# Turning the exp tile e in the first propagate stage: transposing DMAs from SyncE's queue in place of TensorE transposes

## The chip, the cores and the metric

The kernel runs on one core of one Trainium2 chip. The metric is the device time of one execution in microseconds (us). TensorE is called PE, VectorE DVE, ScalarE ACT, GpSimd POOL and SyncE SP. SP only issues DMAs here.

## What is computed

The kernel computes four stacked graph layers on 2048 nodes with 512 features. The stage in question belongs to the first step of the first layer. With h = relu(layernorm(x)) it computes

```
Q = Xa @ W1 ; K = Xa @ W3 ; logits = Q @ W2 @ K.T          # 2048 x 2048
keep, in each row, the largest entries until their softmax mass reaches 0.9
A  = softmax(logits with the rest at -inf, axis=1)
Xf = R @ Xf        # R = (S + I) / its row sums, S is adj
Xa = A @ Xa
```

Here Xf = Xa = h at the start. The three later layers and the second step lie in `stage_second` and `stage_tail`.

## The kernel before

`stage_front` holds the stage. The 2048 rows are cut into T = 16 tiles of 128 rows, and two tiles make a pair: G = 8 pairs. Every fp32 operand of a product is split into a high and a low fp16 part, and a product is three matmuls (high·high, high·low, low·high, lines 171 to 173).

For each tile t the stage does the following. PE makes a row block of logits (`logits_of`, L1429 and L1430) in the first half of PSUM (`ps_l`, printed as n_all). DVE takes its maximum and samples (`peak`), ACT makes the exponentials e (`exponential`, L963) in SBUF (`e`, four buffers, part of `room`). POOL guesses a threshold for a pair (`guess`, `density`, `leave_room`, L986 to L1127). DVE masks e below it (`cut_below`, L1146), gathers candidates (`gather_top`, L1152), sorts them (`sort_rounds`) and finally cuts e (`cut_e`, L1228, which counts up the semaphore `cut`). A product with A needs e turned: e[rows, columns] becomes et[columns, rows]. Before the change PE turns it in fp32 with 16 transposes per tile (`turn_e`, L1442) into `ps_l`; ACT casts the high part from there to `et` (`e_split`, L1558) and DVE subtracts the low part (`low_e`, L1781), in four chunks of 512. `attend(t)` is the product of et with xa (48 matmuls). `rows(t, half)` is the same for R, from `panel`, with 26 and 24 matmuls. `finish(t)` turns the result of attend (eight short transposes, L182).

For R, SP loads a turned panel of adj (`raw_panel`, L1354) and a row block of adj (`adj_row`, L1351). ACT casts the panel (`panel_split`, L1566), DVE makes its low part (`low_panel`, L1797, semaphore `panel_low`), and SP stores it (L1355). SP also stores the split result of rows (L1358) and loads `hu` (L1360), which `sum_r` (L1788) adds.

The order of the work on each engine is written out by hand, as loops over pairs p. In loop p, with t = 2p, PE runs: turn_e(t-2), rows(t, 0), finish(t-3), turn_e(t-1), rows(t, 1), logits(t+2), attend(t-2), logits(t+3), attend(t-1), rows(t+1, 0), finish(t-2), rows(t+1, 1). DVE runs sum_r(t-1), low_panel(t+1), the low parts, cut_below(p), peak(t+2), gather, sum_r(t), low_panel(t+2), gather, peak(t+3), sort, cut_e twice. All of SP's DMAs go through one queue in the order in which SP issues them, and an issue waits on semaphores in line.

Of the kernel before, what the change touches and what calls it, by code (L numbers as in the profile page):

```python
# [6 lines left out]
P = 128  # L7
N = 2048
D = 512
T = N // P  # L10
G = T // 2
DC = D // P
DA = 64
# [915 lines left out]
class Search:  # L929
# [4 lines left out]
    def __init__(self, m, s, ctx, e, ps_l):  # L934
# [7 lines left out]
        self.below = sb("below", [P, 2, N])  # L942
# [198 lines left out]
    def cut_below(self, dve, p):  # L1141
        par = p % self.E
        dve.wait_ge(self.searched, p + 1)
        for b in range(2):
            i = (2 * p + b) % (2 * self.E)
            dve.scalar_tensor_tensor(out=self.below[:, b], in0=self.e[:, i], scalar=self.val["t"][:, par, b:b + 1], in1=self.e[:, i],  # L1146
                                     op0=ALU.is_lt, op1=ALU.mult, accum_out=self.val["under"][:, par, b:b + 1])

    def gather_top(self, dve, b):
        dve.drain()  # L1150
        for g in range(self.segs):
            dve.max(self.cand[:, b, g], self.below[:, b, g * self.width:min(N, (g + 1) * self.width)])  # L1152
# [83 lines left out]
def stage_front(nc, m, a, x_view):  # L1236
# [5 lines left out]
    with ExitStack() as ctx:  # L1242
# [11 lines left out]
        split = {k: u10[:, i].rearrange("p (b a) n -> p b a n", b=2) for i, k in enumerate("ra")}  # L1254
        h = sb("h", [P, 2, D])
        out32 = {k: h[:, i] for i, k in enumerate("ra")}
        turned = sb("turned", [P, 2, 8 * P], F16)
        raw13 = turned[:, 0].bitcast(F32).rearrange("p (i c n) -> p i c n", i=2, c=DC)
        raw2 = sb("raw2", [P, 1, P])
        qs, hu = sb("qs", [P, 2, P], F16), sb("hu", [P, 2, D])  # L1260
        stats, moments, parts = sb("stats", [P, 2, 6]), sb("moments", [P, 2, 2]), sb("parts", [P, 2, 4])
        row_sum = sb("row_sum", [P, 2, 2])
        everything = m.ps("n_all", [P, 8 * 512], F32, ctx)
# [24 lines left out]
        turned_e, e_high, e_low = sem("turned_e"), sem("e_high"), sem("e_low")  # L1288
# [4 lines left out]
        turned_stored = [sem(f"turned_stored{b}") for b in range(2)]  # L1293
# [9 lines left out]
        with nc.Block() as block:  # L1303
            @block.sync
            def _(sp):
                def load_weight(i):
# [33 lines left out]
                for t in range(T):  # L1340
                    b = t % 2
                    if t == 2:
# [13 lines left out]
                    if t >= 2:  # L1356
                        sp.wait_ge(low["r"], t - 1)
                        sp.dma_start(m.nat[B1][t - 2], split["r"][:, b]).then_inc(r_stored[b], 16)  # L1358
                        sp.wait_ge(r_summed, t - 1)
                        sp.dma_start(hu[:, b], m.hu[t]).then_inc(hu_loaded[b], 16)  # L1360
                sp.wait_ge(row_summed, T)
                for c in range(2):
                    for b in range(2):
                        sp.wait_ge(turned_stored[b], 32 * (c + 1))
                    sp.dma_start(m.xt[:, 4 * c:4 * c + 4].rearrange("p t k n -> p t (k n)"),
                                 m.turned[XA1, 4 * c:4 * c + 4].rearrange("t p n -> p t n")).then_inc(xt_loaded, 16)
                for t in (T - 2, T - 1):
                    sp.wait_ge(low["r"], t + 1)
                    sp.dma_start(m.nat[B1][t], split["r"][:, t % 2]).then_inc(r_stored[t % 2], 16)
# [6 lines left out]
            def _(pe):  # L1376
# [41 lines left out]
                def logits_of(t):  # L1418
# [6 lines left out]
                    if t >= 4:  # L1425
                        pe.wait_ge(e_low, 4 * ((t & ~1) - 2))
# [6 lines left out]
                def turn_e(t):  # L1433

                    pe.wait_ge(sel.cut, t + 1)
                    pe.wait_ge(sel.e_made, min(T, (t & ~1) + 4))
                    for c in range(4):
                        if t % 2:
                            pe.wait_ge(e_low, 4 * (t - 1) + c + 1)
                        for j in range(4):  # L1440
                            k = 4 * c + j
                            last = pe.transpose(ps_l[:, k * P:(k + 1) * P], e[:, t % 4, k * P:(k + 1) * P], m.ident32[:, :])  # L1442
                        last.then_inc(turned_e, 1)

                def attend(t):
# [4 lines left out]
                    for c in range(4):  # L1450
                        pe.wait_ge(e_low, 4 * t + c + 1)
                        pairs = [((et[:, b, 0, j], et[:, b, 1, j]), (xa[:, j, 0], xa[:, j, 1])) for j in range(4 * c, 4 * c + 4)]
                        last = product(pe, ps_a, pairs, start=c == 0, stop=c == 3)
                    last.then_inc(a_ready, 1)
# [3111 lines left out]
```

## Time and profile before

| | us |
|---|---|
| median of 3 runs | 1527.36 (1525.95 to 1530.25) |
| the profiled execution | 1531.5 |
| its span in the trace | 1527.2 |
| PE busy in the span | 1401.0 (92%) |
| DVE, ACT, POOL busy | 1131.0, 644.6, 580.4 |
| the 16 DMA engines, 185 to 570 us | 40% by SP's queue, 2.5% by ACT's |

The span runs from the first to the last instruction. The loop over pairs lies between 193.8 us and 552.5 us of the span, and the stage's last instruction of PE at 581 us. PE busy is time in which a matmul is in flight. A queue's share is the time that its packets took over 16 engines' time.

### The profile page before, as it was taken

The numbers are of one execution on the slowest core, as the hardware profiler recorded it, in microseconds if no ns is written. First come the engines' busy times: TensorE is split into PE (matmuls) and PEld (weight loads), VectorE is DVE, ScalarE is ACT, GpSimd is POOL, SyncE is SP. The second block draws the span as 40 slices with busy tenths as digits, with TensorE's granted clock in tenths as the row PEclk, the third lists the DMA queues.
The fourth block names the chain that finished last, engine by engine and source line by source line (L and its number), as shares of the span: only waits on it lengthen the run. The fifth ranks groups of instructions, "written<-read, shape, count | busy, mean of one in ns | idle before, by whom it ended". The sixth has DMA issues, their size and how long they took to land. (4 is left out here: it accounts for less than half of the span.)

```text
span 1527.2 us, 21878 instructions
## 1 busy us (share of the span) xinstructions
PE 1401.0 (92%) x7355; PEld 698.5 (46%) x7355; DVE 1131.0 (74%) x2955; ACT 644.6 (42%) x932; POOL 580.4 (38%) x1304
## 2 busy tenths in 40 slices
PE   5778989999999998899999999999998999995586
PEld 3553445445544443344445444544543444442442
DVE  4555668888889842459999999989756666767794
ACT  4553443444344222583764675452444122222233
POOL 2223304313431300164267666862441323322881
PEclk9999999999999999999999999999999999998798
DMA  4322855353535306012111211132440443331661
GB/s 147 97 98 82 288 195 186 125 177 134 183 128 173 118 21 252 31 49 106 59 45 70 97 56 69 70 138 98 146 185 10 164 152 132 148 136 55 181 203 57
DMA packets 54569, 185.59 MB, mean 122 GB/s; under 512 B 7090, under 2 KB 7090, under 8 KB 41524
## 3 DMA queue, kind: packets, MB, share of 16 engines
q1 hardware_dynamic: 42644, 156.36, 28.9%
q0 software_dynamic: 3840, 12.98, 3.0%
q10 hardware_dynamic: 7968, 14.81, 2.6%
q8 instruction: 59, 0.97, 0.3%
q14 instruction: 58, 0.48, 0.1%
HBM read 136.29 MB, written 47.84 MB: 121 GB/s over the span
## 5 line engine op out<-in xcount | busy, mean ns | idle before, releaser
L986 POOL TENSOR_SCALAR p_table<-p_table 128x2 f32<-128x2 f32 x16 | 14.3, 894 | 307.0 <-ACT room L963 306.3
L1152 DVE MAX8 p_cand<-p_below 128x8 f32<-128x64 f32 (+1 forms) x832 | 121.4, 225 | 2.8
L171 PE MATMUL l_all<-room,panel 128*128 128x512 f16 x256 | 97.7, 382 | 4.5 <-PEq L96 4.5
L171 PE MATMUL n_all<-xa,room 128*128 128x512 f16 x256 | 97.0, 379 | 1.6 <-ACT n_h L1584 1.6
L172 PE MATMUL l_all<-room,panel 128*128 128x512 f16 x256 | 97.7, 382 | 0.0
L173 PE MATMUL l_all<-room,panel 128*128 128x512 f16 x256 | 97.5, 381 | 0.0
L171 PE MATMUL n_all<-xv,panel 128*128 128x512 f16 x256 | 97.5, 381 | 0.0
L172 PE MATMUL n_all<-xv,panel 128*128 128x512 f16 x256 | 97.3, 380 | 0.0
L173 PE MATMUL n_all<-xv,panel 128*128 128x512 f16 x256 | 97.3, 380 | 0.0
L172 PE MATMUL n_all<-xa,room 128*128 128x512 f16 x256 | 97.0, 379 | 0.0
L173 PE MATMUL n_all<-xa,room 128*128 128x512 f16 x256 | 97.0, 379 | 0.0
L171 PE MATMUL p_out_r<-p_xb,panel 128*128 128x512 f16 x256 | 97.0, 379 | 0.0
L172 PE MATMUL p_out_r<-p_xb,panel 128*128 128x512 f16 x256 | 97.0, 379 | 0.0
L173 PE MATMUL p_out_r<-p_xb,panel 128*128 128x512 f16 x256 | 97.0, 379 | 0.0
L171 PE MATMUL p_out_a<-xa,room 128*128 128x512 f16 x256 | 97.0, 379 | 0.0
L172 PE MATMUL p_out_a<-xa,room 128*128 128x512 f16 x256 | 97.0, 379 | 0.0
L173 PE MATMUL p_out_a<-xa,room 128*128 128x512 f16 x256 | 97.0, 379 | 0.0
L963 ACT ACTIVATE room<-n_all,p_table 128x2048 f32<-128x2048 f32 x16 | 31.5, 1968 | 119.8 <-DVE p_table L1138 119.8
L2248 ACT CAST room<-p_logits 128x512 f16<-128x512 f32 x64 | 32.9, 599 | 115.1 <-PE p_logits L2123 115.1
L1146 DVE SCALAR_TENSOR_TENSOR p_below<-room,p_table 128x2048 f32<-128x2048 f32 x32 | 73.9, 2348 | 7.1 <-POOL p_table L1127 6.9
L1172 DVE MAX8 p_top<-p_cand 128x8 f32<-128x256 f32 (+1 forms) x208 | 70.4, 379 | 6.4 <-issue 0.4
L2264 ACT ACTIVATE p_unused<-room,p_table 128x2048 f16<-128x2048 f32 x32 | 64.1, 2002 | 7.8 <-POOL p_table L1093 5.8
(406 smaller groups left out, 3699.0 us busy)
## 6 DMA issues: line engine op xcount, KB each, us to landing
panel<-panels SPq DMA_DIRECT2D x32, 1024.0 KB, 4.8
room<-in_adj SPq DMA_DIRECT2D x20, 1024.0 KB, 7.5
room<-in_adj_panels SPq DMA_DIRECT2D x16, 1024.0 KB, 6.4
panels<-panel SPq DMA_DIRECT2D x16, 1024.0 KB, 9.2
near<-in_adj SPq DMA_DIRECT2D x8, 1024.0 KB, 6.9
table<-l_row ACTq DMA_DIRECT2D x16, 264.0 KB, 2.1
panel<-in_x SPq DMA_DIRECT2D x16, 256.0 KB, 3.7
hu<-n_hu ACTq DMA_DIRECT2D x16, 256.0 KB, 2.3
```

The source lines that it names most:

```text
L171: pe.matmul(out, ah, bh, start=start and i == 0, stop=False)
L172: pe.matmul(out, ah, bl, start=False, stop=False)
L173: last = pe.matmul(out, al, bh, start=False, stop=stop and i == n - 1)
L963: act.activation(self.e[:, t % (2 * self.E)], self.ps_l[:, :], ACT.Exp, bias=self.val["neg_max"][:, par, b:b + 1], scale=L, accum_out=self ...
L986: pool.tensor_scalar(v["goal"], v["total"], P_TOP, None, ALU.mult)
L1146: dve.scalar_tensor_tensor(out=self.below[:, b], in0=self.e[:, i], scalar=self.val["t"][:, par, b:b + 1], in1=self.e[:, i], op0=ALU.is_lt, ...
L1152: dve.max(self.cand[:, b, g], self.below[:, b, g * self.width:min(N, (g + 1) * self.width)])
L1172: dve.max(self.top[:, b, eight], self.cand[:, b].rearrange("p g k -> p (g k)"))
L2248: act.copy(et[:, t % 2, 0, 4 * c:4 * c + 4].rearrange("p j n -> p (j n)"), ps_l[:, chunk(c)]).then_inc(e_high, 1)
L2264: act.activation(unused[:, :], source, ACT.Relu, bias=bias, scale=1.0, accum_out=sel.val["over"][:, p % 3, b:b + 1]).then_inc(sel.probed, 1)
```

## The change

The edits, all in `stage_front` and `Search` for the first stage:

- ACT casts e in its own layout, from SBUF, once per tile: `high_e(t)` writes `eh[:, b, 0]` (128 x 2048), after `cut` and after the transposing DMA that last read this buffer. Both tiles of a pair stand at the head of ACT's loop, ahead of high_r and panel_split.
- POOL subtracts the low part: `low_e(t)` writes `eh[:, b, 1]`. In POOL's loop the two low_e of pair p-2 stand ahead of guess(p), and so behind guess(p-1).
- SP turns both parts with one transposing DMA per tile, `turn_e(t)`: 128 x 4096 fp16 (1024 KB) from `eh` to `et`. It waits for low_e(t) and for attend(t-2). The DMAs for t-4 and t-3 stand at the head of SP's step t, for even t from 4 on.
- PE has no turn_e. attend(t) is one run of 48 matmuls that waits for `e_turned`. logits(t) wait for POOL's low_e(t-4).
- DVE has no low_e. `below` has one buffer in place of two, so cut_below runs tile by tile, each ahead of its own gather, with the second peak ahead of the second gather.
- `turned` and `split_a` have one buffer each. ACT's second copy in take_a(t) waits for finish(t-1) on PE.

```diff
@@ SyncE
+                def turn_e(t):
+                    b = t % 2
+                    sp.wait_ge(e_low, t + 1)
+                    wait(sp, a_ready, t - 1)
+                    sp.dma_start_transpose(et[:, b].rearrange("p a j n -> p (a j) n"),
+                                            eh[:, b].rearrange("p a n -> p (a n)")).then_inc(e_turned[b], 16)
...
                 for t in range(T):
                     b = t % 2
+                    if t > 2 and b == 0:
+                        turn_e(t - 4)
+                        turn_e(t - 3)
...
+                turn_e(T - 4)
+                turn_e(T - 3)
                 sp.wait_ge(row_summed, T)
...
                 for t in (T - 2, T - 1):
+                    turn_e(t)
@@ TensorE
-                    if t >= 4:
-                        pe.wait_ge(e_low, 4 * ((t & ~1) - 2))
+                    wait(pe, e_low, t - 3)
...
+                    pe.wait_ge(e_turned[b], 16 * (t // 2 + 1))
+                    pairs = [((et[:, b, 0, j], et[:, b, 1, j]), (xa[:, j, 0], xa[:, j, 1])) for j in range(T)]
+                    product(pe, ps_a, pairs).then_inc(a_ready, 1)
...
-                    turn_e(t - 2)
                     rows(t, 0)
@@ ScalarE
+                def high_e(t):
+                    act.wait_ge(sel.cut, t + 1)
+                    wait(act, e_turned[t % 2], 16 * (t // 2))
+                    act.copy(eh[:, t % 2, 0], e[:, t % 4]).then_inc(e_high, 1)
...
-                    wait(act, turn_ready, t - 1)
-                    act.copy(split["a"][:, b, 0], out32["a"]).then_inc(high["a"], 1)
+                    wait(act, turn_ready, t)
+                    act.copy(split_a[:, 0], out32["a"]).then_inc(high["a"], 1)
...
                     if p:
-                        for c in range(4):
-                            e_split(t - 2, c)
+                        high_e(t - 2)
+                        high_e(t - 1)
                         high_r(t - 1)
                         panel_split(t + 1)
@@ GpSimd
+                def low_e(t):
+                    pool.wait_ge(e_high, t + 1)
+                    pool.tensor_tensor(eh[:, t % 2, 1], e[:, t % 4], eh[:, t % 2, 0], ALU.subtract).then_inc(e_low, 1)
+
                 sel.begin(pool)
...
+                for p in range(G + 2):
+                    if p > 1:
+                        low_e(2 * p - 4)
+                        low_e(2 * p - 3)
+                    if p < G:
+                        sel.guess(pool, p)
@@ VectorE
-                    low_e(t - 2)
-                    low_out("r", t - 1)
-                    low_e(t - 1)
-                    sel.cut_below(dve, p)
+                    low_r(t - 1)
+                    sel.cut_below(dve, p, (0,))
...
-                    sel.gather_top(dve, 1)
+                    dve.drain()
+                    sel.cut_below(dve, p, (1,))
                     if ahead:
                         sel.peak(dve, q + 1)
-                    low_out("r", t)
-                    low_out("a", t - 2)
+                    sel.gather_top(dve, 1)
+                    low_r(t)
+                    low_a(t - 2)
```

Below is how instructions stand on the engines, from the built programs; a number behind a name counts buffers or semaphores. SP's queue, one pair of the loop, before (`room<-in_adj_panels` is the raw panel, `panels<-panel` the store of the split panel, `nat<-n_u` the store of the split result of rows):

```order
L1351 DMA room<-in_adj 128x2048 [waits n_row_summed_60]
L1354 DMA room<-in_adj_panels 128x2048 [waits n_panel_low_59]
L1355 DMA panels<-panel 128x4096
L1358 DMA nat<-n_u_22 128x1024 [waits n_r_low_73]
L1360 DMA n_hu<-hu 128x512 [waits n_r_summed_68]
L1351 DMA room<-in_adj 128x2048 [waits n_row_summed_60]
L1354 DMA room<-in_adj_panels 128x2048 [waits n_panel_low_59]
```

The same stretch of the changed kernel:

```order
L1364 DMA room<-in_adj 128x2048 [waits n_row_summed_60]
L1367 DMA room<-in_adj_panels 128x2048 [waits n_panel_low_59]
L1368 DMA panels<-panel 128x4096
L1371 DMA nat<-n_u_22 128x1024 [waits n_r_low_74]
L1373 DMA n_hu<-hu 128x512 [waits n_r_summed_69]
L1313 DMA_TRANSPOSE room<-n_eh 128x32x128 [waits n_a_ready_70,n_e_low_63] x2
L1364 DMA room<-in_adj 128x2048 [waits n_row_summed_60]
L1367 DMA room<-in_adj_panels 128x2048 [waits n_panel_low_59]
```

The two transposing DMAs stand behind the five transfers of the step before them, and ahead of the next row block of adj.

ACT at the head of its loop, before (`room<-n_all` is e_split, `panel<-room` panel_split):

```order
L1594 COPY n_turned<-n_all 128x512 [waits n_turn_ready_65,n_turned_stored0_77]
L1596 DMA turned<-n_turned 128x1024 [waits n_turn_read_66]
L1558 CAST room<-n_all 128x512 [waits n_a_ready_69,n_turned_e_62]
L1558 CAST room<-n_all 128x512 [waits n_turned_e_62] x3
L1577 CAST n_u_22<-n_h 128x512 [waits n_r_stored1_76,n_r_summed_68]
L1566 CAST panel<-room 128x2048 [waits n_panel_stored1_57,n_r_ready_67,n_raw_loaded_54]
L1594 COPY n_turned<-n_all 128x512 [waits n_turn_ready_65,n_turned_stored1_78]
L1596 DMA turned<-n_turned 128x1024 [waits n_turn_read_66]
```

And in the changed kernel:

```order
L1587 COPY n_u_22<-n_all 128x512 [waits n_turn_ready_66,n_turned_stored_78]
L1589 DMA turned<-n_u_22 128x1024 [waits n_turn_read_67]
L1553 CAST n_eh<-room 128x2048 [waits n_e_turned0_64,p0_cut_10]
L1553 CAST n_eh<-room 128x2048 [waits n_e_turned1_65,p0_cut_10]
L1571 CAST n_u_22<-n_h 128x512 [waits n_r_stored1_77,n_r_summed_69]
L1560 CAST panel<-room 128x2048 [waits n_panel_stored1_57,n_r_ready_68,n_raw_loaded_54]
```

The casts of e of both tiles now stand together ahead of panel_split, and wait for `cut` in place of PE's transposes.

POOL between two guesses, as a piece of the difference (L1127 is the last instruction of one guess, L986 the first of the next):

```order
 L1125 TENSOR_SCALAR p_table<-p_table 128x2 [waits p0_guessing_6]
 L1127 TENSOR_TENSOR p_table<-p_table 128x2 [waits p0_guessing_6]
+L1693 TENSOR_TENSOR n_eh<-room,n_eh 128x2048 [waits n_e_high_62] x2
 L986 TENSOR_SCALAR p_table<-p_table 128x2 [waits p0_kept_inv_11,p0_moment_5,p0_e_made_4]
 L987 TENSOR_SCALAR p_table<-p_table 128x2
```

The two subtractions stand between one pair's guess and the next.

## Rows read from the trace of the kernel before

**Rows 1.** Busy by stretch: PE, PEld, DVE, ACT, POOL; then clock, DMA share, GB/s

```profile
240.00:300.00 60.00, 59.89 (x310) 29.59 (x309) 52.29 (x137) 22.11 (x29) 24.02 (x62) 1.00 0.46 154
...
480.00:540.00 60.00, 59.11 (x299) 28.77 (x298) 51.67 (x162) 17.02 (x24) 16.35 (x41) 1.00 0.34 119
```

**Rows 2.** PE's groups by line, 185 to 570 us: busy us, mean ns | idle

```profile
L1442 PE MATMUL n_all<-ident,room 128*128 128x128 f32 x256 | 35.3, 287 | 6.0 <-DVE room L1781 5.6
```

**Rows 3.** Timeline of PE: start us, length us, line, operation, [idle before]

```profile
193.80 0.38 PE L1463 MATMUL n_all<-xv,ident 128*128 128x512 f16 x1
...
251.25 0.38 PE L1463 MATMUL n_all<-xv,ident 128*128 128x512 f16 x1
...
402.30 1.91 PE L1442 MATMUL n_all<-ident,room 128*128 128x128 f32 x16
...
404.04 0.38 PE L1463 MATMUL n_all<-xv,ident 128*128 128x512 f16 x1
...
409.66 0.61 PE L182 MATMUL n_all<-ident,n_u 128*128 128x128 f16 x8
...
505.92 0.38 PE L1463 MATMUL n_all<-xv,ident 128*128 128x512 f16 x1
...
552.54 1.91 PE L1442 MATMUL n_all<-ident,room 128*128 128x128 f32 x16
...
554.73 2.26 PE L1442 MATMUL n_all<-ident,room 128*128 128x128 f32 x16
```

**Rows 4.** Timeline of DVE, one pair of the loop

```profile
404.26 0.75 DVE L1788 SCALAR_TENSOR_TENSOR n_h<-n_all,inv_row,n_hu 128x512 f32<-128x512 f32 x1
...
407.49 2.29 DVE L1797 TENSOR_TENSOR panel<-room,panel 128x2048 f16<-128x2048 f32 x1 [2.48 <-ACT panel L1566]
...
432.67 3.42 DVE L1152 MAX8 p_cand<-p_below 128x8 f32<-128x103 f32 x20
436.01 2.27 DVE L1133 TENSOR_REDUCE p_table<-n_all 128x1 f32<-128x2048 f32 x1
...
441.07 0.16 DVE L1160 TENSOR_TENSOR check<-p_table 128x2 f32<-128x2 f32 x1
...
448.95 2.35 DVE L1228 SCALAR_TENSOR_TENSOR room<-room,check 128x2048 f32<-128x2048 f32 x1
...
454.96 0.75 DVE L1788 SCALAR_TENSOR_TENSOR n_h<-n_all,inv_row,n_hu 128x512 f32<-128x512 f32 x1
```

**Rows 5.** Timeline of ACT, the same pair

```profile
405.57 1.89 ACT L1566 CAST panel<-room 128x2048 f16<-128x2048 f32 x1
...
439.83 1.97 ACT L963 ACTIVATE room<-n_all,p_table 128x2048 f32<-128x2048 f32 x1 [8.30 <-DVE p_table L1138]
```

**Rows 6.** Timeline of POOL, first and last of 41 in a guess; then a group

```profile
441.97 0.22 POOL L986 TENSOR_SCALAR p_table<-p_table 128x2 f32<-128x2 f32 x1 [31.83 <-ACT room L963]
...
461.09 0.19 POOL L1127 TENSOR_TENSOR p_table<-p_table 128x2 f32<-128x2 f32 x1
...
L1696 POOL TENSOR_TENSOR xa<-n_h,xa 128x512 f16<-128x512 f32 x16 | 18.4, 1153 | 11.5 <-ACT xa L1530 11.5
```

**Rows 7.** Timeline of SP's issues, the hu load behind the panel store

```profile
413.19 0.70 SPq L1360 DMA_DIRECT2D n_hu<-hu  x1
```

**Rows 8.** DMA issues in 413.1:414 and 389:392: KB each, us to landing

```profile
n_hu<-hu SPq DMA_DIRECT2D x1, 256.0 KB, 7.3
...
nat<-n_u SPq DMA_DIRECT2D x1, 256.0 KB, 2.0
```

**Rows 9.** By stretch again, PE to POOL, clock, DMA share, GB/s: SP's queue full

```profile
418.00:420.00 2.00, 2.00 (x11) 0.89 (x10) 1.88 (x3) 0.00 (x0) 0.00 (x0) 1.00 1.05 413
```

**Rows 10.** DMA packets in the one us from 4 to 5

```profile
DMA packets 623, 0.27 MB, mean 268 GB/s; under 512 B 558, under 2 KB 558, under 8 KB 623
```

**Rows 11.** PE after its longest wait of the loop: timeline, then by stretch

```profile
204.58 1.73 PE L1442 MATMUL n_all<-ident,room 128*128 128x128 f32 x7 [5.00 <-DVE room L1781]
...
208.00:210.00 2.00, 2.00 (x8) 0.74 (x6) 1.84 (x4) 1.74 (x2) 0.00 (x0) 0.54 0.87 299
```

More of the change, by code:

```diff
@@ L941, in __init__ @@
         self.width = -(-N // segs)
-        self.below = sb("below", [P, 2, N])
+        self.below = sb("below", [P, 1 if self.first else 2, N])
         self.cand = sb("cand", [P, 2, segs, 8])
@@ L1139, in peak, with cut_below @@
                           ALU.mult, ALU.add).then_inc(self.max_done, 1)
-    def cut_below(self, dve, p):
+    def cut_below(self, dve, p, tiles=(0, 1)):
         par = p % self.E
         dve.wait_ge(self.searched, p + 1)
-        for b in range(2):
+        for b in tiles:
             i = (2 * p + b) % (2 * self.E)
-            dve.scalar_tensor_tensor(out=self.below[:, b], in0=self.e[:, i], scalar=self.val["t"][:, par, b:b + 1], in1=self.e[:, i],
+            dve.scalar_tensor_tensor(out=self.below[:, 0 if self.first else b], in0=self.e[:, i], scalar=self.val["t"][:, par, b:b + 1], in1=self.e[:, i],
                                      op0=ALU.is_lt, op1=ALU.mult, accum_out=self.val["under"][:, par, b:b + 1])
@@ L1151, in gather_top @@
         for g in range(self.segs):
-            dve.max(self.cand[:, b, g], self.below[:, b, g * self.width:min(N, (g + 1) * self.width)])
+            dve.max(self.cand[:, b, g], self.below[:, 0 if self.first else b, g * self.width:min(N, (g + 1) * self.width)])
     def sort_begin(self, dve, p):
@@ L1253, in stage_front @@
         u10 = sb("u10", [P, 2, DC, D], F16)
-        split = {k: u10[:, i].rearrange("p (b a) n -> p b a n", b=2) for i, k in enumerate("ra")}
+        split_r, split_a = u10[:, 0].rearrange("p (b a) n -> p b a n", b=2), u10[:, 1, 0:2]
+        turned = u10[:, 1, 2:4].rearrange("p a n -> p (a n)")
         h = sb("h", [P, 2, D])
         out32 = {k: h[:, i] for i, k in enumerate("ra")}
-        turned = sb("turned", [P, 2, 8 * P], F16)
-        raw13 = turned[:, 0].bitcast(F32).rearrange("p (i c n) -> p i c n", i=2, c=DC)
-        raw2 = sb("raw2", [P, 1, P])
+        spare = panel[:, 1].rearrange("p a j n -> p (a j n)").bitcast(F32)
+        raw13 = spare[:, 0:2 * DC * DA].rearrange("p (i c n) -> p i c n", i=2, c=DC)
+        raw2 = spare[:, 2 * DC * DA:2 * DC * DA + P].rearrange("p (c n) -> p c n", c=1)
         qs, hu = sb("qs", [P, 2, P], F16), sb("hu", [P, 2, D])
@@ L1292, in stage_front @@
         r_stored = [sem(f"r_stored{b}") for b in range(2)]
-        turned_stored = [sem(f"turned_stored{b}") for b in range(2)]
+        turned_stored = sem("turned_stored")
         xt_loaded = sem("xt_loaded")
@@ L1652, in _ @@
                         finish(t - 3)
-                    if p:
-                        for c in range(4):
-                            e_split(t - 1, c)
                     if p < G - 1:
@@ L1681, in _ @@
                 finish(T - 1)
-                for b in range(2):
-                    act.wait_ge(turned_stored[b], 16 * G)
+                act.wait_ge(turned_stored, 16 * T)
             @block.gpsimd
@@ L1880, in _ @@
                 sum_r(T - 1)
-                low_e(T - 2)
-                low_out("r", T - 1)
-                low_e(T - 1)
-                low_out("a", T - 2)
-                low_out("a", T - 1)
+                low_r(T - 1)
+                low_a(T - 2)
+                low_a(T - 1)
 def x1_at(m, t):
```

82 lines of the change are left out of this document (26 added, 56 removed).

## The prediction

> **What bounds the kernel now.** I read the busy time by stretch first. From 240 to 540 us PE is busy for 59.1 to 59.9 of every 60 us, at the full clock, and DVE for about 52 [rows 1]. So PE sets the pace of the loop. The timeline of PE gives the pace of a pair: rows(t, 0) starts at 251.25 for the second pair and at 505.92 for the seventh, so five pairs take 254.67, or 50.9 each. The first pair took 57.45 (193.80 to 251.25), the last one 46.6, from 505.92 to the turn_e at 552.54 [rows 3]. A matmul of 512 columns costs 0.216 us of pace: 26 of them lie between 404.04 and 409.66 [rows 3]. So rows costs 10.8 us a tile, attend 10.4 (48 matmuls), logits 1.7.
>
> DVE is nearly as full. Its pair in the trace runs from one sum_r at 404.26 to the next at 454.96, 50.7 us, and the one idle stretch in its rows is the wait for ACT's cast of the panel, 2.48 us [rows 4]. Its groups outside the rows leave another such wait and little else. Both engines lose something by the change, so the loop can only get shorter if the new chain through ACT, POOL and the DMA queue keeps up. That chain is what I cost.
>
> **What goes.** PE loses 256 fp32 transposes [rows 2]. A tile of 16 holds PE from 402.30 to 404.04, 1.7 us, and the other tile of the pair some 2.4 with its waits for DVE (from 410.53) [rows 3]. That is 4.2 us a pair, and leaves PE with 50.9 - 4.2 = 46.7 of its own work. DVE loses two low_e of 2.4 us, at the places behind low_panel, so it keeps 46. If nothing new were waited for, 8 x 4.2 = 34 us would go.
>
> **What the new chain needs.** PE now wants the turned tile for attend(t-2) at 5.6 + 0.5 + 5.2 + 1.7 = 13.0 us after the start of rows(t, 0). Two things stand before the landing.
>
> First POOL. A guess runs from 441.97 to 461.28, 19.3 us, behind ACT's exponential at 439.83 [rows 5, 6]. In the pair of the rows it ends 6.2 us after the next rows(t, 0) at 455.07. Only then comes low_e. Its nearest row is the same subtraction on 128x512, 1.153 us [rows 6], so four times that, 4.6 us a tile. The first low part is thus ready some 11 us into the pair, the second at 16. The casts of ACT (128x2048, 1.89 us, as the panel's [rows 5]) lie beside POOL's guess and cost nothing there; the second one delays panel_split by about 0.3 us, since DVE's last cut_e ends just ahead of it.
>
> Second the queue, and this comes later. The transposing DMAs stand behind raw panel, panel store, r store and hu load, which are issued when low_panel ends. In the trace low_panel ends at 409.7 [rows 4], the hu load is issued at 413.19 [rows 7] and lands 7.3 us on, at 420.5 [rows 8], 10.8 us after low_panel. In between the DMA engines are full, share 1.05 at 413 GB/s [rows 9], so it is work in the queue and not latency. A transfer behind it lands at 10.8 + X, where X is the time that the transposing DMA holds the queue.
>
> **X, the unknown.** No transposing DMA is in the trace. From below: 1024 KB at 413 GB/s is 2.5 us [rows 9]. The transfer moves rows of 128 fp16, 256 bytes, so 4096 pieces. In one us at the start of the kernel 623 packets moved, 558 of them small ones of 256 bytes [rows 10]: 4096 pieces at 558 to 850 a us (the second leaves the 65 large ones their own time) take 4.8 to 7.3 us. I take X = 6, as that row is nearest in kind. From above: if each piece cost several packets of that size, because the writes are scattered over 128 partitions, X goes to four times that, 24. So 2.5 to 24, and I hold 12 for the end of the likely part.
>
> The Trainium skill speaks for the lower end: by "Advanced Engine Details and Errata", section X-Bar Transpose (TRN2), a transposing DMA is as fast as a regular one, which would make X 2.5 and the time 1565, the second rival below. Its page "VectorE: DVE Perf Modes", section The three transpose paths, has 1309 ns for one 128x128 block of two-byte elements by DMA; 32 blocks one after another would be an estimate of 42 us for X, and the sum below would end near 2060. No row of this trace shows either.
>
> **The cycle.** With the landing late, the loop closes through it. From the end of logits(t+3) on PE: DVE does peak, low_r and low_a (436.01 to 441.07, 5.1), gather (432.67 to 436.01, 3.3), sort (441.07 to 448.95, 7.9), both cut_e up to sum_r (448.95 to 454.96, 6.0), sum_r to low_panel (404.26 to 407.49, 3.2, plus the 0.3) and low_panel (2.2): 28.0 [rows 4]. Then 10.8 + X to the landing, 10.4 for attend(t-2), 1.7 for logits(t+3). That is 50.9 + X, 56.9 at X = 6. PE then stands idle for some 10 us in each pair. After its one long wait in the loop, 5.00 us, the granted clock was at the lower level (1.2 GHz), 0.54 of full between 208 and 210 us [rows 11]; so from 204.58 to about 209.8, 5.2 us, work ran at half speed, a loss of 2.6. I add it: 59.5 a pair against 50.9, so +8.6. The second tile's DMA lands X later, while attend(t-2) runs, and is hidden up to X = 12. The row block of adj behind both is needed at 40 us into the pair and is hidden too.
>
> **The sum.**
> - Five middle pairs: 5 x 8.6 = +43.
> - First pair: it already holds the wait of 5.00 and its slow clock [rows 11]; +4.
> - Last pair: no raw panel in the queue, 2.5 less; the landing is at 20.6 into the pair (6.3 + 8.3 + 6) against 11.3 wanted, 9.3, with 2.6 for the clock, less the turn_e between (2.2) and a wait of about 1: +8.7.
> - Tail: before, attend(14) starts 4.5 us after rows end (552.54 to 556.99 [rows 3]). Now ACT's casts of tile 14 end about 1 us before that point, POOL needs 4.6, then issue 0.3, the 2.0 us to landing of a transfer alone in the queue [rows 8], and X: 11.6. That is +7.1, and 2.6 for the clock: +9.7.
>
> Together +65 us. The profiled execution took 1531.5, 4.1 above the median of 1527.4; I put the change on the median: 1593. Set-up, the second stage and the tail are the same instructions; the buffers that moved (raw13, raw2, turned) lie in room that is free then, and cost nothing unless a wait appears there that I don't see.
>
> **The rivals.**
> - *Nothing of the queue stands before the transposes* (faster). If the engines of the DMA take them beside the stores, or low_panel comes earlier, only POOL's chain is left: peak and exponential 6.0 (436.01 to 441.97 [rows 4, 6]), guess 19.3, low_e 4.6, issue and latency 2.3, X, attend and logits 12.1: 44.3 + X. At X = 2.5 this is 46.8, PE's own work, with no idle PE and no slow clock: 4.1 less in seven pairs, and the tail +4, so -25, on the median 1502. It decides at X = 6.6, less if the clock falls. The full queue from 410 to 422 us [rows 9] speaks against it. 8 in 100.
> - *As fast as a plain transfer*, X = 2.5, queue in front: each of the eight places 3.5 less, 65 - 28 = +37, 1565. 20 in 100. If the clock also holds, 2.6 less in seven places, 1546; 7 in 100.
> - *Slow transposes.* X = 12 gives +6 in eight places, 1641. Beyond 12 the second tile rules, and a pair is 38.5 + 2X + 2.6 (low_panel's end to landing 10.8 + 2X, attend 10.4, rows 11.3, sum_r to low_panel's end 6.0): at X = 24, 89 a pair, near 1850. 15 in 100 for X above 12.
>
> **How the numbers follow.** Forecast, X from 4 to 12 with the queue in front and the slow clock: 50 in 100, 1593. The range reaches from the case X = 2.5 with the clock held, 1546, to X = 12, 1641: 1546 to 1642. Outside stay the slow transposes (15) and most of the faster rival (5 of its 8). Faster by over 0.3% has 5 in 100, within 0.3% (about what a measurement of this kernel can tell from no change) 3, slower 92: the first rival gives 8, of which 3 end near no change, at X around 6.
>
> **What would show it.** In the changed profile: PE idle before L171 of attend for even tiles, about 10 us, released by the DMA from eh; nearly none for odd tiles (else X is above 12); the granted clock below 1.00 in every pair; SP's transposing DMA issued about 4 us after low_panel ends, and landing X + 7 later. A pair of 59.5 us. It is wrong if PE waits for POOL's low_e at logits(t+2), if the landing is at 13 us into the pair or before, or if SP's own issue of a transposing DMA takes longer than its transfer, which no row here can bound.

## The result and the profile after

| | before | after |
|---|---|---|
| median of 4 runs, us | 1528.8 (1525.95 to 1532.27) | 1582.51 (1581.95 to 1589.43) |
| the profiled execution | 1531.5 | 1589.43 |
| its span | 1527.2 | 1587.2 |

The ratio is 1.0361, with a 95% interval of 1.0323 to 1.0398. The change costs 53.7 us; the forecast was 65. The profiled execution of after is the slowest of its four, so the traces lie 60 us apart.

The page of after, its busy totals:

```profile
PE 1381.9 (87%) x7099; PEld 670.4 (42%) x7099; DVE 1131.3 (71%) x2891; ACT 642.4 (40%) x884; POOL 651.1 (41%) x1320
```

By stretch, against [rows 1] (PE, PEld, DVE, ACT, POOL busy, then clock, DMA share, GB/s):

```profile
240.00:300.00 60.00, 49.98 (x238) 22.72 (x237) 46.74 (x109) 21.28 (x22) 26.70 (x47) 0.91 0.57 167
430.00:490.00 60.00, 50.13 (x235) 22.64 (x234) 46.15 (x106) 20.53 (x22) 26.27 (x44) 0.91 0.57 167
```

PE is no longer full, 50 of 60 us, and its clock falls in every pair. What it waits for, from 185 to 640 us (total, times, longest):

```profile
PE n_all L171 <- DMA room<-n_eh: 83.7, 8, 14.9
PE n_all L171 <- ACT n_h L1578: 1.6, 2, 0.8
PE n_all L1463 <- DVE panel L1788: 0.3, 1, 0.3
```

So there is one wait, for the transposing DMA, eight times, once a pair: the even tile's. The odd tile's is never waited for. The timeline of PE places it (start, length, [idle before]); L1463 is the start of rows(t, 0), as in [rows 3], and L1443 that of logits(t+3).

```profile
191.76 0.39 PE L1463 MATMUL n_all<-xv,ident 128*128 128x512 f16 x1 [0.27 <-DVE panel L1788]
...
254.67 0.38 PE L1463 MATMUL n_all<-xv,ident 128*128 128x512 f16 x1
...
430.78 0.38 PE L1463 MATMUL n_all<-xv,ident 128*128 128x512 f16 x1
...
453.78 0.59 PE L171 MATMUL n_all<-xa,room 128*128 128x512 f16 x1 [9.87 <-DMA room<-n_eh]
...
466.29 0.38 PE L1443 MATMUL n_all<-k_high,qw 128*128 128x512 f16 x1
...
489.61 0.38 PE L1463 MATMUL n_all<-xv,ident 128*128 128x512 f16 x1
...
548.10 0.38 PE L1463 MATMUL n_all<-xv,ident 128*128 128x512 f16 x1
...
604.67 0.61 PE L182 MATMUL n_all<-ident,n_u 128*128 128x128 f16 x8
...
614.30 0.59 PE L171 MATMUL n_all<-xa,room 128*128 128x512 f16 x1 [9.02 <-DMA room<-n_eh]
...
640.40 0.40 PE L182 MATMUL n_all<-ident,n_u 128*128 128x128 f16 x4 [1.71 <-DVE n_u L1784]
```

The last row has its answer in the trace of before:

```profile
580.82 0.40 PE L182 MATMUL n_all<-ident,n_u 128*128 128x128 f16 x4 [1.71 <-DVE n_u L1793]
```

With these rows and [rows 3] the 59.6 us between the two ends of the stage fall into places:

| | before | after | difference | forecast |
|---|---|---|---|---|
| start of the loop | 193.80 | 191.76 | -2.0 | 0 |
| first pair | 57.45 | 62.91 | +5.5 | +4 |
| five middle pairs | 254.67 | 293.43 | +38.8 | +43 |
| last pair | 46.6 | 56.6 | +10.0 | +8.7 |
| tail of the stage | 28.3 | 35.7 | +7.5 | +9.7 |

A middle pair takes 58.69 us, where 59.5 was forecast. What the even tile's DMA waits for stands in three timelines of the pair from 430.78 on. DVE, and behind it its second peak, where the next turn of the cycle begins:

```profile
435.28 4.20 DVE L1788 TENSOR_TENSOR panel<-room,panel 128x2048 f16<-128x2048 f32 x1 [2.67 <-ACT panel L1560]
439.40 4.56 DVE L1780 TENSOR_TENSOR n_u<-n_h,n_u 128x512 f16<-128x512 f32 x1
443.88 2.34 DVE L1146 SCALAR_TENSOR_TENSOR p_below<-room,p_table 128x2048 f32<-128x2048 f32 x1
...
468.21 2.29 DVE L1133 TENSOR_REDUCE p_table<-n_all 128x1 f32<-128x2048 f32 x1 [6.88 <-PE n_all L1444]
```

POOL, both low_e as one row, and SP's issues:

```profile
433.26 10.15 POOL L1693 TENSOR_TENSOR n_eh<-room,n_eh 128x2048 f16<-128x2048 f32 x2
```

```profile
439.51 0.33 SPq L1367 DMA_DIRECT2D room<-in_adj_panels  x1
439.88 0.43 SPq L1368 DMA_DIRECT2D panels<-panel  x1
443.99 0.34 SPq L1371 DMA_DIRECT2D nat<-n_u  x1
444.38 0.78 SPq L1373 DMA_DIRECT2D n_hu<-hu  x1
445.26 11.27 SPq L1313 DMA_TRANSPOSE room<-n_eh  x2
```

Their time to landing, for those issued from 443.5 to 446 us (KB, then us):

```profile
n_hu<-hu SPq DMA_DIRECT2D x1, 256.0 KB, 5.5
room<-n_eh SPq DMA_TRANSPOSE x1, 8.4
```

Two things are to be seen. The hu load lands at 449.9 and the transposed tile at 453.7, so X, the time behind the queue, is 3.8 us. And low_panel takes 4.20 us, where it took 2.29 [rows 4], and low_r 4.56, which takes 0.69 in e5 below; both lie beside POOL's low_e. The numbers fit a lock that one engine holds for a whole instruction. POOL's first low_e takes 4.1 and ends at 437.3; low_panel, come at 435.28, then needs its 2.3 and ends at 439.4; POOL's second starts there and runs 4.1 to 443.4; low_r then needs its 0.7 and ends at 443.9. So low_panel and low_r grow by 5.8 us together, more than the 4.8 that the two low_e took of DVE's time in the kernel before (2.4 each). The Trainium skill, page "SBUF — State Buffer", section SBUF: two separate sides, states this rule: a DVE instruction with two SBUF inputs and a GpSimd one that reads SBUF take a shared port pair in turn, each for its whole length. The rows agree to 0.2 us. The prediction did not weigh it.

### The profile page after: what moved, and what is told of

Read it like the earlier page. It is cut to its first block and busy times, and to the rows that moved or that the text cites. A ratio compares the mean times of both kernels' runs of the same rounds, so it can differ in the third digit from the quotient of the medians.

```text
span 1587.2 us, 21292 instructions
## 1 busy us (share of the span) xinstructions
PE 1381.9 (87%) x7099; PEld 670.4 (42%) x7099; DVE 1131.3 (71%) x2891; ACT 642.4 (40%) x884; POOL 651.1 (41%) x1320
## 5 line engine op out<-in xcount | busy, mean ns | idle before, releaser
L171 PE MATMUL n_all<-xa,room 128*128 128x512 f16 x256 | 103.8, 406 | 85.3 <-DMA room<-n_eh 83.7
L986 POOL TENSOR_SCALAR p_table<-p_table 128x2 f32<-128x2 f32 x16 | 10.0, 627 | 267.3 <-ACT room L963 266.8
L1693 POOL TENSOR_TENSOR n_eh<-room,n_eh 128x2048 f16<-128x2048 f32 x16 | 77.5, 4868 | 70.7 <-ACT n_eh L1553 70.7
L172 PE MATMUL n_all<-xa,room 128*128 128x512 f16 x256 | 103.4, 404 | 0.0
L173 PE MATMUL n_all<-xa,room 128*128 128x512 f16 x256 | 102.6, 401 | 0.0
L1788 DVE TENSOR_TENSOR panel<-room,panel 128x2048 f16<-128x2048 f32 x16 | 51.0, 3185 | 41.6 <-ACT panel L1560 41.6
L171 PEld LDWEIGHTS n_all<-xa,room 128*128 128x128 f16 x256 | 26.3, 103 | 122.6 <-issue 94.1
```

What stands on the lines that cost most here:

```text
L171: pe.matmul(out, ah, bh, start=start and i == 0, stop=False)
L172: pe.matmul(out, ah, bl, start=False, stop=False)
L173: last = pe.matmul(out, al, bh, start=False, stop=stop and i == n - 1)
L986: pool.tensor_scalar(v["goal"], v["total"], P_TOP, None, ALU.mult)
L1693: pool.tensor_tensor(eh[:, t % 2, 1], e[:, t % 4], eh[:, t % 2, 0], ALU.subtract).then_inc(e_low, 1)
L1788: dve.tensor_tensor(panel[:, t % 2, 1], raw_panel[:, :], panel[:, t % 2, 0], ALU.subtract).then_inc(panel_low, 1)
```

## The experiments

Each is an edit of the changed kernel unless it says otherwise; "wait" is PE's wait for `room<-n_eh` from 185 to 640 us or the end of the stage.

**e5: low parts on DVE.** POOL's low_e goes back to DVE, behind low_panel and low_r.

```diff
@@ VectorE
                     low_panel(t + 1)
+                    low_e(t - 2)
                     low_r(t - 1)
+                    low_e(t - 1)
```

> The changed kernel with the low part of e subtracted by DVE, one 128x2048 instruction per tile behind low_panel and behind low_r, in place of POOL. Theory (in the changed kernel DVE's low_panel at the head of a pair takes 4.20 in place of 2.29 us because POOL's subtraction reads and writes SBUF at the same time, and it lies on the chain to the transposes): low_panel is back at 2.3, 1.9 us less in each pair, the two new subtractions lie in DVE's wait for logits; a pair of about 56.8, time 1569. Rival (low_panel is longer for another reason, such as the DMA traffic): it stays at 4.2 and the time stays at 1583 or rises with DVE's 4.6 us more work a pair.

Measured: 1578.59 (ratio to before 1.0326, 1.0305 to 1.0347). One pair: DVE, SP, the start of attend on PE, and the wait:

```profile
432.71 2.29 DVE L1785 TENSOR_TENSOR panel<-room,panel 128x2048 f16<-128x2048 f32 x1 [2.67 <-ACT panel L1560]
434.92 2.28 DVE L1773 TENSOR_TENSOR n_eh<-room,n_eh 128x2048 f16<-128x2048 f32 x1
437.12 0.69 DVE L1777 TENSOR_TENSOR n_u<-n_h,n_u 128x512 f16<-128x512 f32 x1
```

```profile
438.81 13.60 SPq L1313 DMA_TRANSPOSE room<-n_eh  x2
```

```profile
449.34 0.58 PE L171 MATMUL n_all<-xa,room 128*128 128x512 f16 x1 [7.99 <-DMA room<-n_eh]
```

```profile
PE n_all L171 <- DMA room<-n_eh: 67.4, 8, 10.7
```

Without POOL's subtraction low_panel and low_r are back at 2.29 and 0.69: the contention is shown. But only 4 us come back, where 14 were expected. In the traces a middle pair is 1.4 shorter and not 1.9, as the slow clock behind the wait costs 2.4 a pair in the mean here and 1.9 in the changed kernel; the rest of the gap lies between trace and median. The transposing DMA is issued 3.8 us after low_panel's end at 435.0, not 5.8, and attend starts, as in the changed kernel (439.5 to 453.8), 14.3 us after that end: the DMA only stands in the queue longer. So what counts is when the raw panel enters the queue, and that the queue stands in front.

**e3 and e4: X measured.** In front of the even tile's transposing DMA stands the same one a second time (e3), or a plain copy of the same 1 MB (e4), and SP waits for it.

```diff
@@ SyncE, turn_e
+                    if b == 0:
+                        sp.dma_start_transpose(et[:, b]..., eh[:, b]...).then_inc(first_done, 16)   # e3
+                        sp.dma_start(et[:, b]..., eh[:, b]...).then_inc(first_done, 16)             # e4
+                        sp.wait_ge(first_done, 16 * (t // 2 + 1))
```

> The changed kernel, with the even tile of each pair turned twice: a first transposing DMA of the same 1024 KB to the same place, waited for by SyncE, then the real one. Theory: the landing that PE waits for comes later by one whole transposing DMA alone in the queue, which in the changed kernel takes 6.7 us at least from issue to landing; eight times that is +54, so about 1636. If the landing were not what the loop closes through (rival: DVE's or POOL's own work does), less than 20 us would be added.

> As the run that turns the even tile twice, but the first of the two is a plain copy of the same 1024 KB between the same two places, not transposed (the real transposing DMA overwrites it). Its distance from that run is what transposing costs over copying. Theory (a transposing DMA of 1024 KB holds the queue for 4.8 us, a plain one for about 2.5): landing some 4.7 us later in eight places, +38, about 1620, and 16 under the run with two transposes. Rival (a transposing DMA is as fast as a plain one): the two runs agree within 5 us.

Measured: e3 1642.74, e4 1633.65, so +60 and +51. The first DMA and the pair behind it, e3:

```profile
404.96 6.79 SPq L1315 DMA_TRANSPOSE room<-n_eh  x1
413.77 9.85 SPq L1318 DMA_TRANSPOSE room<-n_eh  x2
```

and e4:

```profile
402.90 0.48 SPq L1315 DMA_DIRECT2D room<-n_eh  x1
409.96 9.80 SPq L1318 DMA_TRANSPOSE room<-n_eh  x2
```

From issue to the next issue the transposing DMA takes 8.8 us here and the plain one 7.1; in the other four middle pairs it is 8.3 to 8.4 against 6.9 to 7.2. So the transposing one costs 1.3 us more as a rule, 1.7 in the pair shown. With little or nothing in front, in the last pair and the tail, it is 6.7 to 6.8 against 4.6 to 4.7, so some 2.1 more. Neither forecast of e4 held: the two runs lie 9 us apart, where 16 or under 5 was expected, and both took longer than forecast (by 7 and 14 us). SP itself is held 4.9 us by a transposing issue with nothing in front of it (9.8 for two), 6.8 by the one behind the queue, and 0.5 by a plain one.

**e1 and e2: the place in the queue.** Both transposing DMAs are issued in SP's odd step: behind the raw panel load, ahead of the stores (e1), or ahead of the wait for low_panel and so ahead of all of it (e2).

```diff
@@ SyncE
-                    if t > 2 and b == 0:
-                        turn_e(t - 4)
-                        turn_e(t - 3)
...
+                    if t > 2 and b == 1:      # e2
+                        turn_e(t - 3)
+                        turn_e(t - 2)
                     sp.wait_ge(panel_low, t + 1)
                     if 2 <= t < T - 1:
                         sp.dma_start(raw_panel[:, :], m.adj_panels[t + 1]).then_inc(raw_loaded, 16)
+                    if t > 2 and b == 1:      # e1
+                        turn_e(t - 3)
+                        turn_e(t - 2)
```

> The changed kernel with one move in SyncE's program: both transposing DMAs of a pair are issued one step earlier, behind the load of the raw panel and ahead of the panel store, the store of the rows result and the hu load (they were behind all of these). Theory (the queue in front of the transposes sets the landing): about 1.5 MB less stands before them, so PE's wait before attend of the even tiles falls from 10 us to 3 or less, a pair from 58.7 to about 51, the granted clock stays up in most pairs, and the time comes to 1530, that of the kernel before. Rival (POOL's chain guess, low_e already sets the landing in the changed kernel): PE's wait stays near 10 us and the time near 1583.

> Edit: both transposing DMAs of a pair are issued in SP's odd step ahead of the wait for low_panel, the raw panel load behind them; POOL still makes both low parts. Theory 1 (the wait of attend is the place in SP's queue, tied to the end of low_panel): with the first transposing DMA issued when POOL's first low part ends, about 7 us into the pair, it lands near 14 us, the wait of the even tile falls from 10 us to about 1, but SP is held about 11 us by the two issues, so the raw panel load leaves some 9 us later and DVE waits 4 to 6 us for the next panel: a pair of 51.5 to 54.5, time 1530 to 1555. Theory 2 (rival: the transposing DMA costs by itself, whatever its place, because it holds the engines of the DMA and slows the other loads): the wait stays above 4 us or others of the same size appear, time 1560 or more.

Measured: e1 1557.25 (1.0197, 1.018 to 1.0214), e2 1542.26 (1.0101, 1.0085 to 1.0118). The waits of e1 and then of e2:

```profile
PE n_all L171 <- DMA room<-n_eh: 50.5, 8, 10.8
```

```profile
PE n_all L171 <- DMA room<-n_eh: 35.7, 8, 9.0
```

In e1 the wait of a middle pair is 5.2 us, half of what it was, and a pair 54.5. That is less than its theory promised (3 or less, 1530): the raw panel, tied to low_panel's end, still stands in front. In e2 the wait is 1.2 to 4.1 and a pair 51.9. SP in one pair of e2, with the DMA traffic of the stretch from 410 to 416 us behind it:

```profile
409.32 10.80 SPq L1313 DMA_TRANSPOSE room<-n_eh  x2
420.17 0.60 SPq L1367 DMA_DIRECT2D room<-in_adj_panels  x1
```

```profile
GB/s 0 0 0 68 222 227 213 208 212 215 222 212 213 224 215 215 222 218 215 217 218 218 218 217 217 220 218 218 218 215 218 218 218 213 183 183 39 0 0 0
...
q1 hardware_dynamic: 4128, 1.05, 91.4%
issues: line engine op xcount, KB each, median us to landing
room<-n_eh SPq DMA_TRANSPOSE x2, 6.7
```

The transposing DMA, alone, lands 6.7 us after its issue, and moves its 1.05 MB at some 217 GB/s, 4.8 us, half of what the queue carries with plain transfers [rows 9], in 4128 packets (4096 would be its 256-byte rows). The wait that is left (landing at 416.0, 16.9 us after rows(t, 0) at 399.12, where 13.0 is wanted) is now POOL's: its guess ends at 405.2, its first low_e 4.1 later. The raw panel, issued 8.8 us late, is hardly missed: DVE's wait for its cast is 2.8 to 3.5 us, 2.5 before. The place in the queue was thus 40 of the 54 us.

But that wait no longer sets the pair. DVE's second peak, which waited 6.88 us for logits in the changed kernel, starts here as soon as DVE has ended its cut:

```profile
433.53 2.29 DVE L1133 TENSOR_REDUCE p_table<-n_all 128x1 f32<-128x2048 f32 x1
```

From 245 to 480 us DVE has no wait above 0.3 us in e2 but those for the panel's casts. So DVE sets the pace, and its sum comes out: 46 of its own by the prediction, and 5.8 lost beside POOL, 51.8.

**e7 and e8: the even tile first.** DVE makes the even tile's low part right behind sum_r, and its transposing DMA goes ahead of low_panel; the odd tile's DMA stays at the head of the next step. The odd low part is POOL's, held until low_panel is done (e7), or DVE's (e8).

```diff
@@ SyncE
                     if t > 2 and b == 0:
-                        turn_e(t - 4)
                         turn_e(t - 3)
...
+                    if t > 2 and b == 1:
+                        turn_e(t - 3)
                     sp.wait_ge(panel_low, t + 1)
@@ VectorE
                     sum_r(t - 1)
+                    low_e(t - 2)
                     low_panel(t + 1)
+                    low_e(t - 1)              # e8
```

> Edit: the low part of the even tile is made by DVE right behind sum_r and its transposing DMA is issued ahead of the wait for low_panel; the low part of the odd tile stays on POOL but waits for low_panel, and its transposing DMA keeps the place behind the hu load. Theory 1 (place in the queue, plus the slow low_panel while POOL subtracts): first landing about 12 us into the pair, no wait of attend above 1 us, low_panel back to 2.3 us, DVE has one low_e (2.4 us) less than in the kernel before; PE needs 46.7 of its own, DVE 48.4 and its wait for the panel's cast, so a pair of 48.5 to 51: time 1505 to 1530, no slower than before. Theory 2 (the transposing DMAs cost by themselves): waits of 4 us or more remain at attend, the raw panel or hu, and the time is 1550 or more.

> Edit: as the run that has the even tile's low part on DVE and its transposing DMA ahead of low_panel, but the odd tile's low part is on DVE too, behind low_panel, so POOL subtracts nothing in the loop. Theory 1: DVE then carries both low parts as before the change, 50.7 us of a pair, and sets the pace: 50.5 to 52 a pair, time 1525 to 1540. If POOL's subtraction beside DVE is what costs in the mixed version, this one is the faster of the two; if not, it is slower by up to 2.4 us a pair, 15 us in all. Theory 2 (the transposing DMAs cost by themselves): 1550 or more.

Measured: e7 1533.92 (1.0048, 1.0032 to 1.0065), e8 1522.80 (0.997, 0.9957 to 0.9983). e7 is 4 us above its range and e8 2 below its own. With the odd low part on POOL the kernel is 11 us slower than with both on DVE. The lock has only moved to the first cut_below, whose two inputs are also in SBUF (e7, then e8):

```profile
449.87 6.15 DVE L1146 SCALAR_TENSOR_TENSOR p_below<-room,p_table 128x2048 f32<-128x2048 f32 x1
```

```profile
449.51 2.35 DVE L1146 SCALAR_TENSOR_TENSOR p_below<-room,p_table 128x2048 f32<-128x2048 f32 x1
```

It loses 3.8 us in each pair, where DVE's own low_e costs 2.3; a middle pair takes 49.7 us in e7 and 48.2 in e8. Most of the rest is in the tail: there DVE's own low_e of tile 14 lies beside POOL's of tile 15 and takes 5.8 us instead of 2.3, and PE waits 12.9 for the turned tile instead of 9.4.

The pair of e8 is shorter than the 50.5 expected, though DVE makes both low parts as before the change. The even one now fills DVE's wait for the panel's cast, 2.48 us in [rows 4]:

```profile
444.50 2.29 DVE L1785 TENSOR_TENSOR panel<-room,panel 128x2048 f16<-128x2048 f32 x1 [0.47 <-ACT panel L1560]
```

**e9 and e11: DVE's order alone, in the kernel before.** e9 has one buffer `below`, cut_below tile by tile, and the second peak ahead of the second gather; e11 leaves the peak where it was.

```diff
@@ VectorE, kernel before
-                    sel.cut_below(dve, p)
+                    sel.cut_below(dve, p, (0,))
...
                         low_panel(t + 2)
-                    sel.gather_top(dve, 1)
+                    dve.drain()
+                    sel.cut_below(dve, p, (1,))
                     if ahead:
                         sel.peak(dve, q + 1)
+                    sel.gather_top(dve, 1)     # e9; in e11 the gather stays ahead of the peak
```

> Edit: the kernel before with one part of the change alone: one buffer `below`, cut_below tile by tile, each ahead of its gather, the second peak ahead of the second gather. The prediction held that this costs nothing: 1528 within 5. Rival: the second peak, which stands ahead of a gather now, or the cut behind the wait for sum_r moves logits and exponentials by 3.3 us and lengthens a pair by 1 to 2: 1535 to 1542.

> Edit: the kernel before with one buffer `below` and cut_below tile by tile, but the second peak behind the second gather as it was. The run with the whole reorder alone took 1548.6, and DVE's peaks there waited 23.2 us for logits instead of 2.5. Theory 1 (the place of the peak is what costs): 1528 within 4 here. Theory 2 (the single buffer costs, because the second cut_below now stands behind sum_r and low_panel and the first gather): 1540 to 1550.

Measured: e9 1548.55 (1.0134, 1.0117 to 1.0151), e11 1553.20 (1.0158, 1.0139 to 1.0177). The theory that it costs nothing failed both times, and both runs lie above the range of its rival too (by 7 and 3 us). This part alone costs 21 to 26 us in the kernel before, and it is the buffer, not the place of the peak. DVE's wait in e11, from 245 to 530 us:

```profile
DVE p_table L1133 <- PE n_all L1430: 19.2, 5, 3.9
```

Before, both cuts stood ahead of the first peak and filled the time until its logits came. With one buffer the second cut has to wait for the first gather, and DVE stands 3.8 us in each pair.

**e10: the peak's place in the changed kernel.** The second gather goes ahead of the second peak.

```diff
@@ VectorE
+                    sel.gather_top(dve, 1)
                     if ahead:
                         sel.peak(dve, q + 1)
-                    sel.gather_top(dve, 1)
```

> Edit: the changed kernel with one line moved back: on DVE the second gather stands ahead of the second peak, as in the kernel before (cut_below still goes tile by tile through one buffer). Theory 1 (DVE's reorder was part of the loss): in the changed kernel DVE waits 6.2 us a pair for the logits that the second peak reads, and the gather of 3.3 us comes only behind it, on the chain that sets the pair; moved ahead it fits into that wait, so each of 6 pairs is 3.3 us shorter and the wait of attend goes from 10 to about 6.6: 1583 - 20 = 1563. Theory 2 (the reorder matters only in the kernel before, since here the chain runs over POOL's guess or the DMA queue): within 5 of 1583.

Measured: 1585.56 (1.0384, 1.0367 to 1.0402), 3 us above the changed kernel with intervals that overlap, so nothing gained. DVE's waits in it, 185 to 640 us:

```profile
DVE p_table L1133 <- PE n_all L1444: 23.2, 6, 6.9
DVE n_h L1775 <- PE n_all L173: 18.9, 7, 3.5
```

The wait for logits falls from 43.7 to 23.2, and a wait of sum_r for PE's rows takes its place (3.5 in the changed kernel). So a second chain lies just under the first: rows end, cast, low_panel, queue, attend, logits, attend, rows. It makes a pair of 58.05, 0.64 under the 58.69.

**e12: the tail of e8.** ACT's casts of tiles 14 and 15 go between the two halves of take_a(13), and DVE's two low parts ahead of sum_r(15).

```diff
@@ ScalarE
-                        take_a(t - 1)
+                        scale_a(t - 1)
+                        if p == G - 1:
+                            high_e(T - 2)
+                            high_e(T - 1)
+                        cast_a(t - 1)
...
-                high_e(T - 2)
-                high_e(T - 1)
@@ VectorE
+                    if p == G - 1:
+                        low_e(T - 2)
+                        low_e(T - 1)
                     low_a(t - 1)
```

> Edit: the version with both low parts on DVE and the even tile's transposing DMA ahead of low_panel, and, in the last pair, ACT's casts of e for tiles 14 and 15 between the two halves of take_a(13) and DVE's two low parts ahead of sum_r(15). There PE waits 9.36 us for the turned tile 14, because the casts stand behind a wait for PE's finish. Theory 1: the casts start about 5 us earlier, at the end of the cuts, the first transposing DMA about 8 us earlier, and the wait falls from 9.4 to about 1: 1522.8 - 8 = 1515, and some 0.8% under the kernel before. Theory 2: the transposing DMA of tile 14 then meets the transfers of the tail, or the engines wait for one another in another place, and less than 3 us come back: 1520 or more.

Measured: 1516.27 (0.9928, 0.9916 to 0.994), so 11 us under the kernel before. PE's wait for the turned tile 14 fell from 9.4 us to 2.4. The wait, and the stretch of the middle pairs, to be set beside [rows 1]:

```profile
PE n_all L171 <- DMA room<-n_eh: 16.6, 7, 5.2
```

```profile
240.00:480.00 240.00, 234.63 (x1135) 107.50 (x1134) 214.12 (x521) 99.33 (x100) 80.58 (x202) 0.99 0.72 204
```

A pair takes 48.3 us. PE is busy for 97.8% of the stretch, and the clock is at 0.99.

**e13: e12 with the gather ahead of the peak** (the edit of e10).

> Edit: the fastest version so far (both low parts on DVE, the even tile's transposing DMA ahead of low_panel, the last pair's casts and low parts early) with the second gather ahead of the second peak. Alone in the changed kernel that place made no difference. Theory 1 (the pair of 48.3 us is set by DVE, which is busy without a gap but for the wait for the panel's cast, so the order of two of its steps shifts nothing): within 4 of 1516. Theory 2 (the chain from the second peak over the exponential and POOL's guess sets the pair, and the gather ahead of the peak puts 3.3 us on it): 6 pairs of +3.3, 1530 to 1536.

Measured: 1520.08 (0.9954, 0.9937 to 0.9972). It is 4 us above e12, with intervals that just touch, and not the 14 or more of its second theory. A middle pair takes 49.1 us, 0.8 more and not 3.3: the chain over the peak does not set the pair.

## Why the prediction was right, and where it missed

**The bound and what goes: right.** Without its wait and slow clock (1.9 us in the mean of the five middle pairs) PE's pair is 58.69 - 10.0 - 1.9 = 46.8, against 46.7 by the working.

**The mechanism: right.** One wait, before attend of the even tile, of 9.9 to 10.0 us in the middle pairs (forecast: about 10), released by the DMA, none for the odd tile. e1 and e2 show that the queue in front of it is the cause.

**The cycle: right in its sum, with two steps wrong that cancel.** From the end of logits(t+3):

| step | forecast | measured |
|---|---|---|
| DVE to low_panel's end | 28.0 | 30.1 (468.2 to 498.3) |
| low_panel's end to landing | 10.8 + 6 = 16.8 | 14.3 |
| attend, with the slow clock | 10.4 + 2.6 | 12.5 (453.78 to 466.29) |
| logits, to DVE's peak | 1.7 | 1.9 (466.29 to 468.21) |
| pair | 59.5 | 58.8 |

The 2.1 too little of the first step and the 2.5 too much of the second nearly cancel. That the pair came so near to its forecast is in part luck.

- *Low_panel at 2.2 was wrong*: 4.2, by POOL's subtraction beside it, shown by e5. The prediction cost every step from rows in which POOL did not subtract beside it, and let DVE "keep 46". What DVE gained by losing its low_e went back in waits for the port.
- *X = 6 was too high*: 3.8 behind the queue, within the range from 2.5 to 24. The row of small packets [rows 10] gave 4.8 as its lower end, and it moved for 4.8 us when it was alone (e2); behind the queue only 3.8 show between the two landings. Why it is less there was not tried. "As fast as a plain transfer" was near, though not exact: e3 and e4 put 1.3 to 1.7 us between the two behind the queue, and 2.1 with little or nothing in front. The Trainium skill, page "Advanced Engine Details and Errata", section X-Bar Transpose (TRN2), has the two equal; the runs differ from it, 8.3 to 8.8 against 6.9 to 7.2 us, and they decide. Its page "VectorE: DVE Perf Modes", section The three transpose paths, has 1309 ns for one block: here 32 blocks in one DMA land in 6.7 us, 0.21 a block, so the product of 42 us was no price of it.

**The clock: right.** The first two stretches behind the wait are at half (1.2 GHz), and the third is nearly back at full:

```profile
454.00:456.00 2.00, 2.00 (x6) 0.74 (x5) 0.11 (x1) 1.86 (x2) 0.00 (x0) 0.50 1.17 218
456.00:458.00 2.00, 2.00 (x7) 0.62 (x6) 1.41 (x1) 0.56 (x1) 0.00 (x0) 0.50 1.29 226
458.00:460.00 2.00, 2.00 (x10) 0.93 (x9) 1.91 (x2) 0.00 (x0) 0.00 (x0) 0.96 0.76 262
```

Attend takes 12.5 instead of 10.4, a loss of 2.1; in the five middle pairs the loss is 1.3 to 2.9 (forecast 2.6).

**POOL.** Its guess ended 2.5 us into the pair and not 6.2, and the two low_e took 10.15 and not 9.2, with 2.1 of that spent waiting for DVE. The low parts were ready at 6.5 and 12.6, not at 11 and 16. The queue hid that, as forecast; in e2 it is what PE waits for.

**The first rival, nothing of the queue in front,** was tested by e2. Its chain of 44.3 + X, with X about 4.8 and 2.1 for the clock, gives 51.2; a pair of e2 takes 51.9. That is near by chance. DVE waits for no logits in e2, so the pair is set by DVE's own work and the 5.8 us that it loses beside POOL, which the rival did not have. And "no slow clock" needs the wait to be gone: it is still 1.2 to 4.1 us.

**The signs that it named.** The transposing DMA was issued 5.8 us after low_panel's end and not about 4, since the store of rows ahead of it waits for low_r, and landed 8.4 later and not X + 7 = 13. One sign of being wrong, SP's issue taking longer than the transfer, came about: SP is held 4.9 us alone and 11.3 by the two behind the queue, against 4.8 and 3.8 for the transfer. It did no harm, as the row block of adj that SP issues next was waited for by no engine in the middle pairs.

**What was not costed.** DVE's new order and the single `below` were passed over without a term. Alone in the kernel before they cost 21 to 26 us (e9, e11). In the changed kernel the place of the peak costs nothing (e10). The single buffer was not tried there by itself; in the trace its second cut_below ends 6.9 us before DVE's next peak can start (468.21), so it delays nothing that PE waits for. Whether a second buffer would make e12 faster was not tried. The sum was not hurt, but that was the cover of a worse wait.

**The total.** +53.7 against +65. In the traces, where the parts can be told apart, it is +59.6: the middle pairs are 4.2 under forecast, the tail 2.2 under, the start 2.0 under, the first and last pair 2.8 over. The tail's forecast has a slip of 0.3: its terms give 11.9 from the end of rows to attend(14) and not 11.6; 9.6 was measured. The spans lie 60.0 apart, so the rest of the program adds nothing. The medians lie 53.7 apart, since the profiled execution of after is 6.9 above its median and that of before 2.7, and the time outside the span is 2.1 less in after.

## What to carry to other kernels

A step that leaves a full engine for a DMA queue is only free if its issue does not stand behind transfers that wait for the same engines: here the kernel with the two DMAs behind the stores is 54 us slower, and with the even tile's ahead of low_panel and both low parts on DVE 5 us faster, 11 with the tail mended. Before a subtraction is moved from DVE to POOL, look at which instructions of DVE with two SBUF inputs will lie beside it, and add POOL's time to theirs. And a buffer that is halved orders steps that were free before: ask what filled each wait.

## What the hardware did that was not expected

- DVE and POOL in turn, not side by side, where DVE's instruction has two inputs in SBUF: low_panel 2.29 to 4.20 us, low_r 0.69 to 4.56, cut_below 2.35 to 6.15 (e7), and POOL's second low_e 4.1 to 6.1.
- A transposing DMA of 1 MB, issued when the queue is empty, holds SP for some 4.9 us and lands in 6.7; a plain one of the same data holds it 0.5 and lands in 4.6 (e4, tail). Behind 2.5 MB of other transfers SP is held 11.3 for two transposing ones.
- With the same traffic ahead of it in the queue, the transposing DMA of e5 was issued 2.0 us earlier after low_panel's end and still landed 14.3 us after it.
